# Two attention layers on one image per core: another order of work in the opening of layer 1

## What was changed

It has six parts, all for layer 1.

- The float32 form of the right input tiles 2 and 3 is made by VectorE instead of ScalarE, and their low part by VectorE instead of GpSimd, after its last x1 tile.
- ScalarE makes the high parts of all four right tiles (and the float32 form of tiles 0 and 1) before it reads the first query bank; before, tiles 2 and 3 came after three of those reads.
- ScalarE reads the two high parts of K1 ahead of the values.
- TensorE's list: the maxima against K0 trail the K1 products by one tile, the Q1 products come after all K1 products, and the maxima against K1 stand between them.
- K0 and K1 swap their PSUM banks in layer 1, and the second half of the values waits only for the reads of K0.
- VectorE computes the bias of the residual (two 128 x 4 operations) after the opening instead of before it.

```diff
-H_BY_ACT = ((1, 0), (3, 0), (0, 1), (1, 1), (2, 1), (3, 1))
-LOW_BY_POOL = ((0, 1), (1, 1), (2, 1), (3, 1))
-RIGHT_BEFORE_ACT = (0, 0, 3, 3)
+H_BY_ACT = ((1, 0), (3, 0), (0, 1), (1, 1))
+LOW_BY_POOL = ((0, 1), (1, 1))
+RIGHT_BEFORE_ACT = (0, 0, 0, 0)
...
-X1_STEPS = (..., ('x1', 1, 1), ('x1', 2, 1), ('x1', 3, 1))
+X1_STEPS = (..., ('x1', 1, 1), ('x1', 2, 1), ('x1', 3, 1), ('h', 2, 1), ('h', 3, 1), ('low', 2, 1), ('low', 3, 1))
...
-    next_acts = [i for i in open_acts if i[1] in (Q0, K0)] + [i for i in open_acts if i[1] == "v"] + \
-        [i for i in open_acts if i[1] in (K1, Q1)]
+    next_acts = [i for i in open_acts if i[1] in (Q0, K0)] + [("high", K1, 0), ("high", K1, 1), ("high", "v"),
+                 ("whole", "v"), ("whole", K1), ("high", Q1, 0), ("high", Q1, 1), ("whole", Q1)]
...
-                     {Q0: o_bank[0], Q1: s_bank[1], K0: g_bank[0], K1: g_bank[1], "v": o_bank[1]}]
+                     {Q0: o_bank[0], Q1: s_bank[1], K0: g_bank[1], K1: g_bank[0], "v": o_bank[1]}]
...
                     for k in range(CT):
                         pe.wait_ge(*x_split(L, k, 1))
                         open_products(L, K1, k)
-                        first_maximum(k)
-                        if k < 2:
-                            open_products(L, Q1, k)
-                    for k in range(2, CT):
+                        if k:
+                            first_maximum(k - 1)
+                    open_products(L, Q1, 0)
+                    first_maximum(CT - 1)
+                    for k in range(1, CT):
+                        first_maximum(QT + k - 1)
                         open_products(L, Q1, k)
-                    for n in range(QT):
-                        first_maximum(QT + n)
-
-                pe.wait_ge(open_act, L * ACTS + OPEN_ACT[L][("whole", K1)] + 1)
-                pe.wait_ge(open_low, (L + 1) * LOWS)
+                    first_maximum(2 * QT - 1)
+
+                pe.wait_ge(open_act, L * ACTS + OPEN_ACT[L][("whole", K0)] + 1)
+                pe.wait_ge(open_low, L * LOWS + open_lows.index((K0, 0)) + 1)
...
+            open_layer(1)
             bias_of_x1()
-            open_layer(1)
             attend(1)
```

More of the change, by code:

```diff
@@ L58 @@
 EARLY_SLOT = 29
-H_BY_ACT = ((1, 0), (3, 0), (0, 1), (1, 1), (2, 1), (3, 1))
-LOW_BY_POOL = ((0, 1), (1, 1), (2, 1), (3, 1))
-RIGHT_BEFORE_ACT = (0, 0, 3, 3)
+H_BY_ACT = ((1, 0), (3, 0), (0, 1), (1, 1))
+LOW_BY_POOL = ((0, 1), (1, 1))
+RIGHT_BEFORE_ACT = (0, 0, 0, 0)
 WARM_OPEN = (18, 14)
 WARM_NEXT = (11, 60)
-X1_STEPS = (('h', 0, 0), ('x1', 1, 0), ('low', 0, 0), ('x1', 2, 0), ('x1', 3, 0), ('low', 1, 0), ('h', 2, 0), ('low', 2, 0), ('x1', 0, 1), ('low', 3, 0), ('x1', 1, 1), ('x1', 2, 1), ('x1', 3, 1))
+X1_STEPS = (('h', 0, 0), ('x1', 1, 0), ('low', 0, 0), ('x1', 2, 0), ('x1', 3, 0), ('low', 1, 0), ('h', 2, 0), ('low', 2, 0), ('x1', 0, 1), ('low', 3, 0), ('x1', 1, 1), ('x1', 2, 1), ('x1', 3, 1), ('h', 2, 1), ('h', 3, 1), ('low', 2, 1), ('low', 3, 1))
 X1_ORDER = ((0, 0), *((k, nh) for what, k, nh in X1_STEPS if what == "x1"))
@@ L314, in build_program @@
         open_bank = [{Q0: o_bank[0], Q1: o_bank[1], K0: g_bank[0], K1: g_bank[1], "v": s_bank[1]},
-                     {Q0: o_bank[0], Q1: s_bank[1], K0: g_bank[0], K1: g_bank[1], "v": o_bank[1]}]
+                     {Q0: o_bank[0], Q1: s_bank[1], K0: g_bank[1], K1: g_bank[0], "v": o_bank[1]}]
+        assert all(open_bank[L][K0] is g_bank[INDEX[("v", L, 0, 1)] % 2] for L in range(LAYERS))
         x_loaded = [[sem(f"x_loaded{nh}_{k}") for k in range(CT)] for nh in range(NH)]
```

## The program it belongs to

```python
# x: (8, 512, 32, 32) float32; per core one image: 512 channels x 1024 positions
# layer 0
q, k, v = w_qkv @ x                                   # 8 heads of 64 channels
o = softmax(q.T @ k / 8) @ v                          # per head, 1024 x 1024 scores
x1 = group_norm(w_proj @ o) * gamma + beta + x        # 8 groups
# layer 1
h = group_norm(x1) * norm_w + norm_b                  # 8 groups
q, k, v = qkv_w @ h + qkv_b
o = softmax(q.T @ k / 8) @ v
y = x1 + proj_w @ o + proj_b
```

## The kernel as it stood

| what | value |
|---|---|
| times of three runs | 487.66, 511.04, 541.25 us |
| the profiled execution's own time | 486.63 us |
| its span on the slowest core (core 6) | 485.1 us |
| spans of all eight cores | 482.7 to 485.1 us |
| busy: TensorE, ScalarE, GpSimd, VectorE | 95%, 79%, 68%, 66% of the span |
| chain that ended last: TensorE, ScalarE, issue, VectorE | 76%, 10%, 6%, 4% |
| opening of layer 1, from the last value of the norm to the first scores | 248.06 to 274.56 us |

### One profiled run, no edit

How to read it: one execution, slowest core, us unless ns; L and a number is a source line. 1 busy time by engine, 2 the same in 40 slices (tenths; PEclk the granted TensorE clock), 3 DMA queues, 4 the chain that set the end, 5 groups by cost and what they waited for, 6 DMA issues and landing times.

```text
span 485.1 us, 15030 instructions; the slowest of 8 cores (482.7 to 485.1 us)
## 1 busy us (share of the span) xinstructions
PE 462.6 (95%) x5387; PEld 288.9 (60%) x5387; DVE 320.3 (66%) x602; ACT 385.6 (79%) x722; POOL 330.1 (68%) x298
## 2 busy tenths in 40 slices
PE   6899999999999999899988899999999999999997
PEld 4454666567655666556464546765577566675564
DVE  3888684787569857815685776957674688573034
ACT  4967787899889988995749577988988889979830
POOL 7665678568966897993015565884688658979910
PEclk9999999999999999999999899999999999999999
DMA  7910140110000400200000100200100012000004
GB/s 211 290 24 12 32 134 2 23 24 2 3 14 13 131 4 2 66 3 3 1 1 3 38 7 23 68 3 12 35 3 2 2 24 68 2 5 2 1 24 151
DMA packets 10999, 17.78 MB, mean 37 GB/s; under 512 B 1456, under 2 KB 6064, under 8 KB 10928
## 3 DMA queue, kind: packets, MB, share of 16 engines
q1 hardware_dynamic: 10928, 16.83, 12.0%
HBM read 10.50 MB, written 2.10 MB: 26 GB/s over the span
## 4 chain that ended last, share of the span: by engine, by line
PE 76%; ACT 10%; issue 6%; DVE 4%; DMA 2%; SPq 1%; POOL 1%; ACTq 0%; DVEq 0%; POOLq 0%
PE g_bank L661 19%; PE s_bank L738 11%; PE s_bank L739 10%; PE m_bank L677 7%; PE o_bank L757 5%; PE o_bank L758 5%; PE o_bank L759 5%; PE g_bank L692 3%; ACT p_f L1045 3%; ACT p_hi L1046 3%; PE o_bank L677 3%; PE s_bank L692 2%; DMA x_f<-x 2%; PE m_bank L692 2%; DVE maxes L1171 1%
## 5 line engine op out<-in xcount | busy, mean ns | idle before, releaser
L570 POOL TENSOR_TENSOR p_lo<-p_f,p_hi 128x512 f16<-128x512 f32 x252 | 294.1, 1187 | 88.4 <-ACT p_hi L1046 87.2
L1045 ACT ACTIVATE p_f<-s_bank 128x512 f32<-128x512 f32 x256 | 154.4, 603 | 43.8 <-PE s_bank L739 39.6
L1046 ACT ACTIVATE p_hi<-s_bank 128x512 f16<-128x512 f32 x256 | 154.4, 603 | 0.0
L1171 DVE TENSOR_REDUCE maxes<-m_bank 128x1 f32<-128x512 f32 x182 | 121.5, 686 | 31.1 <-PE m_bank L677 29.8
L738 PE MATMUL s_bank<-q_a,k_a 128*128 128x512 f16 x256 | 97.0, 379 | 7.0 <-ACT p_hi L1046 3.4
L758 PE MATMUL o_bank<-v,p_hi 128*128 128x64 f16 x960 | 99.4, 193 | 0.3 <-issue 0.3
L757 PE MATMUL o_bank<-v,p_hi 128*128 128x65 f16 x960 | 99.4, 194 | 0.2 <-DVE o_pair L1192 0.2
L759 PE MATMUL o_bank<-v,p_lo 128*128 128x65 f16 x960 | 99.0, 193 | 0.0
L739 PE MATMUL s_bank<-q_b,k_b 128*128 128x512 f16 x256 | 96.8, 378 | 0.0
L757 PEld LDWEIGHTS o_bank<-v,p_hi 128*128 128x128 f16 x960 | 88.5, 97 | 8.4 <-issue 1.1
L758 PEld LDWEIGHTS o_bank<-v,p_hi 128*128 128x128 f16 x960 | 88.0, 99 | 7.8 <-issue 0.4
(11 more groups left out here) (245 smaller groups left out, 748.7 us busy)
## 6 DMA issues: line engine op xcount, KB each, us to landing
w_in<-w_qkv SPq DMA_DIRECT2D x5, 768.0 KB, 6.6
x_f<-x SPq DMA_DIRECT2D x8, 256.0 KB, 7.7
proj_in<-w_proj SPq DMA_DIRECT2D x4, 512.0 KB, 6.0
k_b<-k_a SPq DMA_DIRECT2D x16, 128.0 KB, 2.3
q_a<-q_a SPq DMA_DIRECT2D x14, 128.0 KB, 2.3
out<-y SPq DMA_DIRECT2D x7, 256.0 KB, 2.2
y<-w_qkv SPq DMA_DIRECT2D x2, 768.0 KB, 12.4
w_in<-w_qkv SPq DMA_DIRECT2D x4, 192.0 KB, 6.0
```

The lines of the kernel that those rows point to most:

```text
L570: pool.tensor_tensor(p_lo[:, u % 2, mt, :], p_f32[:, T // 2 % RING, half_cols(T % 2)], p_hi[:, u % 2, mt, :], ALU.subtract).then_inc(p_res ...
L1045: act.activation(p_f32[:, j % RING, half_cols(T % 2)], s[:, :], ACT.Exp, scale=EXP_SCALE)
L1046: act.activation(p_hi[:, u % 2, T % MT, :], s[:, :], ACT.Exp, scale=EXP_SCALE).then_inc(p_made, 1)
L1171: dve.tensor_reduce(maxes[:, h, mh, nt:nt + 1], m[:, :], AX.X, ALU.max).then_inc(max_read, 1)
```

## A guess before measuring

The prediction took ScalarE to bound layer 1's opening, some 26 us. Gains of 2.2 us (order) and 0.6 us (clock), less 0.2 us (bias), made about 2.6 us: 486.6 to about 484.2 us, range 481.5 to 488.0.

## On the chip

Change in run time: -0.3%.

| | before | after |
|---|---|---|
| median time, all runs | 487.67 us (8 runs) | 485.53 us (8 runs, 485.24 to 486.39) |
| ratio of times | | 0.997, 95% interval 0.9959 to 0.9982 |
| profiled execution, its own time | 486.63 us | 485.26 us |
| span of the slowest core | 485.1 us (core 6) | 483.7 us (core 4) |
| mean granted clock of the eight cores | 0.996 on five, 0.999 to 1.000 on three | 0.999 to 1.000 on all |

The change is a gain of 0.3%: 1.5 us of 487, with an interval of 0.9 to 2.0 us.

What follows compares the result with a forecast made beforehand.

Steps and rivals of the forecast that it cites:

- the first term: In layer 1's opening, the new order starts the second half of the values near 266.8 rather than 269.01: 2.2 us.
- ScalarE bounds the opening, and two tiles taken from it let K1 end earlier: Layer 1's opening: ScalarE busy 3.90 of 4 us; without two float32 tiles, K1 ends near 262.1, high keys 2.8 us earlier.
- First K1 maximum 2.7 us earlier: In layer 1's opening, the first maximum against K1 starts at about 264.0 instead of 266.74.
- contrary case: Layer 1's opening: first maxima slip over 1 us, low clock covers it all, about 489 us; no chance of its own given.
- Second half of the values 2.2 us earlier: In layer 1's opening, the values' second half starts near 266.8 rather than 269.01, as Q1 products fill only some gaps.
- The slots are unchanged and start earlier by that much: Behind layer 1's opening, the slots stay as they were and the whole gain of about 2.6 us reaches the end.
- A clock fall shortened by 0.6 us: After the second half of the values starts, where the clock was 0.68, fuller TensorE makes the fall shorter: 0.6 us gained.
- 0.2 us for the bias: Ahead of layer 1's first slots, VectorE now computes the bias, which takes 0.2 us off the gain.

## Review

### Why the direction was right and the size wrong

The main cause of the measured 1.5 us is TensorE's clock, not the earlier keys. In the kernel before, TensorE's clock fell from 2.4 to 1.2 GHz for most of the second half of layer 1's values on five of eight cores of the profiled run: the granted clock there is 0.57 to 0.68 in the mean of four us, and products of 128 columns started 0.11 us apart instead of 0.056. Those cores took 27.2 to 27.3 us from the last value of the norm to layer 1's first exponential, the other three 25.9. After the change all eight take 25.5 to 25.7 us at a clock of 1.00, and since the slowest core sets the time and was one of the fallen cores in 30 of 34 runs of before, the loss of about 1.4 us disappears from the metric. The number that shows it: 14 unused products, added on TensorE ahead of that stretch in the kernel before with nothing else changed, gave a ratio of 0.9975 (0.9965 to 0.9984), against 0.997 (0.9959 to 0.9982) for the whole change; no core's clock fell, and all eight took 25.8 us. What TensorE did before the fall was to wait, with 2.24 us busy of four; with the unused products it was busy 3.79. The Trainium skill's "TensorE: Matmul & The Clock Gate", section "What's actually happening", has the clock set by how busy the engine has been lately, and the run with the unused products agrees.

The prediction was 484.2 us and the measured median is 485.53. Its terms do not quite give its number: 2.2 us for the order, 0.6 us for the clock and 0.2 us off for the bias are 2.6 us, which from 486.6 leads to 484.0. The step that failed is the first term, the gain of the new order: 2.2 us were counted, and 0.25 us reached the first exponential. Point by point:

- **ScalarE bounds the opening, and two tiles taken from it let K1 end earlier: right in kind.** The products of the last K1 tile no longer wait for GpSimd, and the high keys come 15.0 us after the norm instead of 16.9. That is 1.9 us earlier, where 2.8 had been counted. TensorE was expected to run K1 and the K0 maxima without a wait; it stood idle 0.80 us for the low key of K0, whose maxima stand between the K1 products.
- **First K1 maximum 2.7 us earlier: 1.6 us.** The first maximum against K0 came 1.6 us later than before (13.06 us after the norm, was 11.46). ScalarE reads the first queries and keys only after two more right tiles, and VectorE comes to the low key at 11.96 us. The forecast had named this delay, but only in its contrary case, and had left it out of its sum. The two float32 tiles on VectorE took 2.18 us beside GpSimd, where such a tile took 0.54 us alone.
- **Second half of the values 2.2 us earlier: 1.1 us.** The shortfall of the K1 maxima, passed on.
- **"The slots are unchanged and start earlier by that much": wrong.** The new order makes Q1 last, and SyncE's list has the copy of Q1 in front of the shift row, which the first scores need. The row was ready 1.07 us earlier than on a core of before whose clock held, but was issued 0.91 us after it was ready (before: 0.07), and TensorE waited 0.79 us for it. Of 1.07 us, 0.25 reached the scores. With the row issued ahead of the Q1 copy the scores came 0.85 us earlier again, which shows that the queue's order was the limit. No list but those of the compute engines had been followed in the forecast.
- **A clock fall shortened by 0.6 us: mis-sized.** The fall did not get shorter, it was gone, which is worth 1.4 us and is by far the largest term. It was read from one core alone; the three cores of before with spans below 483 us were those whose clock had not fallen.
- **0.2 us for the bias: hidden at first.** In the changed kernel the part behind the first exponential took no longer than before. Once the shift row was issued first, the bias in front of the first slots cost 0.6 us, and moving it behind slot 13 gave that back: ratio 0.9958 (0.9942 to 0.9975).
- **The contrary case** (first maxima over 1 us late, low clock all over the opening, 489 us): its first half happened (1.6 us late), its second did not: the clock held.

The sum, as measured: 1.4 us from the clock on the cores that set the time, and 0.25 us from the order on any core. By the times of whole runs it is a little less, 1.2 us for the unused products alone and 1.5 us for the whole change, as the slowest core is one of eight whose spans differ anyway (482.1 to 483.7 us after the change). The two errors, an order counted 2 us too high and a clock counted 0.8 us too low, partly cancelled; that the forecast came within 1.3 us is in part luck. What exactly keeps the clock up after the change is not settled. It is not the Q1 products between the K1 maxima, since the changed kernel with TensorE's old order fell in only 1 of 80 core records. The idle pieces lie elsewhere in both kernels, and no run varied their place alone.

### What to carry to other kernels

Before costing a reorder on a kernel that runs on several cores, compare the granted clock and the same stretch on all of them: a fast and a slow core with identical lists show what the clock takes, and as a test that costs one line, an idle stretch of TensorE can be filled with unused products. When an operand is moved to the end of an order, follow it into the queue that copies it: everything behind that copy in the list is moved too. Read a gain at the event that the next stage waits for (here the landed shift row), not at the last product.

### What the runs showed of the hardware

- TensorE's clock fell although no single wait before it was longer than about 1.1 us (on core 0, which fell, 1.05 us before the first K1 maximum, then 0.42 and 0.22 us). Core 4, with the same list, the same waits within 0.01 us and 2.16 us busy in the four from 264 us, as on core 0, kept it; in the 34 runs of before about a third of the core records (94 of 272) show a lowered mean clock. Filled up to 3.79 us busy of four, the same stretch left none of 96 core records lowered. But waits alone do not decide it: in the kernel before with only TensorE's list reordered, TensorE waited 1.50 and later 1.38 us and was busy 2.10 and 2.62 us in two stretches of four, and the clock held on that core, as on six others.
- A 128 x 4 operation of VectorE that takes 0.16 us took 0.80 us beside GpSimd's 1.16 us operation, and ended within 0.02 us of its end (274.65 and 274.63); in the kernel before the same operation took 0.51 us in the same way. A float32 tile of 128 x 512 took 0.77 and then 1.48 us beside GpSimd, 0.54 us alone, and each ended 0.28 us after GpSimd's operation beside it (257.64 and 257.36, 259.04 and 258.76). The Trainium skill's "SBUF — State Buffer", section "Who interferes with whom", has VectorE and GpSimd share a pair of ports that one instruction holds whole while the other waits. The small operation agrees with it. The large tiles fit less closely: with the whole 0.54 us still to do at GpSimd's end the first would have ended at 257.90 and not at 257.64, and the second, which started 0.04 us ahead of GpSimd's operation, was held up all the same.
